# First edge stage of a two-layer graph network: tiles of 128 edges made disjoint in pairs, GpSimd's scatters issued in pairs

## The edit

`across` marks, for each pair of tiles, which edges of the first have the key of which edge of the second. A further product per pair adds the second tile's values to the first tile's sums; edges of the second tile whose key stands in the first are sent to the spare row. GpSimd then issues the two scatters of a pair directly one after the other, and waits for landed scatters only ahead of a pair. The order of a batch on GpSimd was T T S0 T T S1 G G S2 G G S3 (T: target gather, G: source gather, S: scatter) and is T T S0 S1 T T G G S2 S3 G G.

```diff
@@ -238,6 +238,8 @@
         parts_ready = sem("parts_ready")
         rows_psum = sem("rows_psum")
         same_ready = sem("same_ready")
+        across_ready = sem("across_ready")
+        pair_ready = sem("pair_ready")
         hot_ready = sem("hot_ready")
         earlier_ready = sem("earlier_ready")
         count_ready = sem("count_ready")
@@ -531,7 +533,7 @@
             def scatter(b, u, j):
                 before, = counts(pool, 16 * (J * b + j))
                 pool.wait_ge(const_pool, CONSTS)
-                if is_past(b, 1) or j > 0:
+                if (is_past(b, 1) or j > 1) and j % 2 == 0:
                     pool.wait_ge(added, before)
                 nc.gpsimd.indirect_dma_start(
                     x1, bass.IndirectOffsetOnAxis(ap=r_idx[u][:, j:j + 1], axis=0),
@@ -546,19 +548,16 @@
                     pool.wait_ge(sum_ready, i - 1)
                     pool.wait_ge(sidx_ready, i - 1)
                     scatter(i - 2, u, 0)
+                    scatter(i - 2, u, 1)
                 if fetch:
                     gather(i + 2, u, (J + 2, J + 3))
-                if add:
-                    scatter(i - 2, u, 1)
-                if fetch:
                     sources_may_be_gathered(i + 2)
                     gather(i + 2, u, (0, 1))
                 if add:
                     scatter(i - 2, u, 2)
+                    scatter(i - 2, u, 3)
                 if fetch:
                     gather(i + 2, u, (2, 3))
-                if add:
-                    scatter(i - 2, u, 3)
 
             for b in range(2):
                 targets_may_be_gathered(b)
@@ -831,6 +830,10 @@
                 nc.vector.tensor_tensor(same[:], ps_a[:, 0:512].rearrange("p (j e) -> p j e", j=J),
                                         edge_f[:, 0:J].unsqueeze(2).to_broadcast([P, J, P]), ALU.is_equal
                                         ).then_inc(same_ready, 1)
+                by_pair = edge_f[:, 0:J].rearrange("p (k i) -> p k i", i=2)
+                nc.vector.tensor_tensor(across[:], ps_a[:, 0:512].rearrange("p (k i e) -> p k i e", i=2, e=P)[:, :, 0],
+                                        by_pair[:, :, 1].unsqueeze(2).to_broadcast([P, J // 2, P]), ALU.is_equal
+                                        ).then_inc(across_ready, 1)
                 if is_past(b, 1):
                     dve.wait_ge(o_psum, b)
                 nc.vector.tensor_scalar(type_hot[:], ps_a[0:TR, 512:1024], type_of_row[:], None, ALU.is_equal
@@ -838,9 +841,15 @@
                 dve.wait_ge(same_ready, b + 1)
                 nc.vector.tensor_tensor(earlier[:], same[:], lower[:].unsqueeze(1).to_broadcast([P, J, P]), ALU.mult
                                         ).then_inc(earlier_ready, 1)
+                dve.wait_ge(across_ready, b + 1)
+                nc.vector.tensor_reduce(pair_count[:], across[:], AX.X, ALU.add).then_inc(pair_ready, 1)
                 dve.wait_ge(earlier_ready, b + 1)
                 nc.vector.tensor_reduce(count[:], earlier[:], AX.X, ALU.add).then_inc(count_ready, 1)
-                dve.wait_ge(count_ready, b + 1)
+                odd = count[:].rearrange("p (k i) -> p k i", i=2)[:, :, 1]
+                dve.wait_ge(pair_ready, b + 1)
+                dve.wait_ge(count_ready, 2 * b + 1)
+                nc.vector.tensor_tensor(odd, odd, pair_count[:], ALU.add).then_inc(count_ready, 1)
+                dve.wait_ge(count_ready, 2 * b + 2)
                 nc.vector.scalar_tensor_tensor(moved[:], count[:], 0.0, edge_f[:, J:2 * J], ALU.is_gt, ALU.mult
                                                ).then_inc(moved_ready, 1)
                 dve.wait_ge(moved_ready, b + 1)
@@ -1375,13 +1384,17 @@
             def tile_sums(b):
                 pe.wait_ge(o_ready, b + 1)
                 pe.wait_ge(same_ready, b + 1)
+                pe.wait_ge(across_ready, b + 1)
                 if exists(b + 2):
                     pe.wait_ge(soft, 8 * (b + 2) + 1)
                 else:
                     pe.wait_ge(hot_ready, b + 1)
                 for j in range(J):
                     last = nc.tensor.matmul(ps_a[:, P * j:P * (j + 1)], same[:, j, :], out_e[:, j, :],
-                                            start=True, stop=True)
+                                            start=True, stop=(j % 2 == 1))
+                    if j % 2 == 0:
+                        nc.tensor.matmul(ps_a[:, P * j:P * (j + 1)], across[:, j // 2, :], out_e[:, j + 1, :],
+                                         start=False, stop=True)
                 last.then_inc(sum_psum, 1)
 
             def body(i, u):
```

## What the kernel has to compute

```python
h = jnp.maximum(_layernorm(x, axis=-1), 0.0)
# first layer, _L0_gnn_ref (edge = (src, dst))
Q = (h @ Wq.T + bq).reshape(-1, 8, 32); K = ...; V = ...
scores = jnp.einsum('ehd,egd->ehg', Q[src], K[tgt]) * scale
attn = jax.nn.softmax(scores, axis=-1)
msg = jnp.einsum('ehg,egd->ehd', attn, V[tgt]).reshape(-1, 256)
out_e = (msg + edge_emb[edge_types]) @ Wo.T + bo
x = x + jax.ops.segment_sum(out_e, src, num_segments=50000)
# second layer, _L1_gnn_ref
h = jnp.maximum(_layernorm(x, axis=-1), 0.0)
hr = jnp.einsum('nd,rdo->rno', h, weight)
agg = jax.ops.segment_sum(hr[edge_type, src], dst, num_segments=50000)
x = x + jax.nn.relu(agg + h @ self_loop_weight + bias)
```

## Where the time went without the edit

| | |
|---|---|
| time, median of 3 runs | 3854.02 us (3842.34 to 3854.03) |
| profiled execution: its own time | 3855.79 us |
| its span in the trace | 3854.0 us |
| TensorE busy | 2830.3 us (73%) |
| VectorE busy | 2768.0 us (72%) |
| ScalarE busy | 2670.1 us (69%) |
| GpSimd busy | 2720.1 us (71%) |
| GpSimd, gathers of the first edge stage | 787.5 us, 784 of 1004 ns |
| GpSimd, scatters of the first edge stage | 335.9 + 320.1 us, 2 x 196 of 1714 and 1633 ns |
| chain of waits by engine | issue 37%, GpSimd 29%, DMA 11%, VectorE 9%, TensorE 7%, ScalarE 5% |

### One profiled run, no edit

One profiled execution on the slowest core, in us unless ns is written; L12 is line 12 of the kernel. 1 busy time (PEld: TensorE's weight loads), 2 busy tenths in 40 slices (PEclk: granted clock), 3 DMA queues, 4 the chain that ended last, 5 costly groups with the idle time before them and its releaser, 6 DMA issues.

```text
span 3854.0 us, 114356 instructions
## 1 busy us (share of the span) xinstructions
PE 2830.3 (73%) x41360; PEld 2027.8 (53%) x41360; DVE 2768.0 (72%) x6872; ACT 2670.1 (69%) x6035; POOL 2720.1 (71%) x2142
## 2 busy tenths in 40 slices
PE   0058888889898888888886028778777888776576
PEld 0047777777777777777775014334343434343565
DVE  6656666667666666666673877777777777776798
ACT  6857777777777777777774976666666666665676
POOL 3447777777777777777774548888888888887332
PEclk9999999999999999999997559999999999998888
DMA  9924444344444444444443963333333333332787
GB/s 349 415 93 85 85 80 85 80 87 84 84 86 85 86 83 83 87 82 81 85 87 56 323 222 40 40 41 41 41 41 41 41 41 41 41 41 34 251 288 262
DMA packets 395873, 413.78 MB, mean 107 GB/s; under 512 B 66026, under 2 KB 319743, under 8 KB 395828
## 3 DMA queue, kind: packets, MB, share of 16 engines
q0 software_dynamic: 150528, 128.58, 22.9%
q1 hardware_dynamic: 242026, 282.65, 21.8%
q10 hardware_dynamic: 3274, 2.02, 0.2%
HBM read 181.75 MB, written 179.85 MB: 94 GB/s over the span
## 4 chain that ended last, share of the span: by engine, by line
issue 37%; POOL 29%; DMA 11%; DVE 9%; PE 7%; ACT 5%; SPq 1%; POOLq 1%; ACTq 1%; DVEq 0%
POOL hg L513 11%; POOL agg L598 8%; POOL x L536 6%; POOL hg L581 3%; DMA hg<-h,g_idx 2%; DVE stats L665 2%; DMA agg<-summed_b,s_idx_b 2%; PE psum L1284 2%; DMA a_blk<-in_x 1%; DMA agg<-summed,s_idx 1%; ACT vT L1058 1%; DMA k_blk<-x 1%; ACT a_turned L1058 1%; ACT own_sc L1058 1%; DMA a_blk<-x 1%
## 5 line engine op out<-in xcount | busy, mean ns | idle before, releaser
L513 POOL DMA_INDIRECT hg<-h,g_idx x784 | 787.5, 1004 | 255.6 <-issue 247.2
L491 POOL TENSOR_TENSOR rstd<-var_e,minus_half 128x7 f32<-128x7 f32 x168 | 248.7, 1480 | 378.3 <-DVE var_e L672 288.9
L1450 PE MATMUL psum<-w_rel,hTs 128*128 128x512 f32 x784 | 407.6, 645 | 106.4 <-DVE own_sc L960 97.6
L581 POOL DMA_INDIRECT hg<-h,g_idx x392 | 391.3, 998 | 131.0 <-issue 124.9
L1124 ACT COPY k_blk<-psum 32x1024 f32<-32x1024 f32 x392 | 393.2, 1003 | 85.6 <-PE psum L1284 72.1
L799 DVE TENSOR_TENSOR q_tok<-psum,bq_cols 128x512 f32<-128x512 f32 x196 | 126.3, 686 | 432.5 <-PE psum L1284 432.4
L1450 PE MATMUL psum<-w_rel,hTd 128*128 128x512 f32 x784 | 382.9, 611 | 67.6 <-DVE own_sc L960 55.7
L1111 ACT COPY a_blk<-a_turned 32x1024 f32<-32x1024 f32 x392 | 409.1, 1044 | 9.4
L536 POOL DMA_INDIRECT x<-summed,s_idx x196 | 335.9, 1714 | 103.3 <-issue 66.8
L536 POOL DMA_INDIRECT x<-summed_b,s_idx_b x196 | 320.1, 1633 | 97.8 <-issue 72.6
L598 POOL DMA_INDIRECT agg<-summed,s_idx x196 | 313.6, 1600 | 73.1 <-issue 56.7
(11 more groups left out here) (200 smaller groups left out, 7800.8 us busy)
## 6 DMA issues: line engine op xcount, KB each, us to landing
m_dense<-m_strip SPq DMA_DIRECT2D x1568, 32.0 KB
agg<-b_self SPq DMA_DIRECT2D x98, 256.0 KB
k_blk<-x SPq DMA_DIRECT2D x56, 448.0 KB, 4.6
a_blk<-x SPq DMA_DIRECT2D x56, 448.0 KB, 4.8
hg<-h,g_idx POOLq DMA_INDIRECT x1176, 2.6
k_blk<-in_x SPq DMA_DIRECT2D x28, 448.0 KB, 8.1
x<-k_blk SPq DMA_DIRECT2D x28, 448.0 KB, 8.4
h<-own_sc SPq DMA_DIRECT2D x28, 448.0 KB, 4.4
```

What stands on the lines that cost most here:

```text
L491: nc.gpsimd.tensor_tensor(rstd[:, part], var_e[:, part], minus_half[:, part], ALU.pow).then_inc(s.rstd, 1)
L513: nc.gpsimd.indirect_dma_start(hg[:, 2 * J * u + s, :], None, h1, bass.IndirectOffsetOnAxis(ap=g_idx[:, 2 * J * u + s:2 * J * u + s + 1], ...
L581: nc.gpsimd.indirect_dma_start(hg[:, J * u + j, :], None, h2, bass.IndirectOffsetOnAxis(ap=g_idx[:, J * u + j:J * u + j + 1], axis=0)).the ...
L1450: last = nc.tensor.matmul(y[:, 512 * a:512 * (a + 1)], r_T[u][:, P * j:P * (j + 1)], w_rel[:, 4 * a:4 * (a + 1), :].rearrange("p r o -> p ...
```

## Expected

The prediction took GpSimd to bound the first edge stage: 1.5 us of new idle time less 0.35 us of dropped waits, 1.15 us a batch times 98 batches, 113 us slower, gave 3965 us, range 3895 to 4025.

## Timing with the edit

The edit cost 7.7% of the run time.

The changed kernel took 4152.91 us (median of 4 runs, 4145.34 to 4157.76), the kernel before 3854.03 us in the same session: a ratio of 1.0775, 95% interval [1.0738, 1.0811]. It is slower by 299 us, where 111 us had been forecast (3965 us, range 3895 to 4025). The direction was right and the size was not.

A forecast was written before the change was run, and what follows sets the result against it.

The forecast's parts named there:

- What bounds the stage: In the first edge stage GpSimd sets the pace, issuing eight gathers and four scatters a batch almost without a break, 18.75 us each.
- The main cause: GpSimd's new order leaves only two target gathers between the last source gather and the next first scatter; net loss 1.15 us a batch.
- This ring: Last source gather, transposes, sums, ScalarE's copy, next batch's first scatter: a closed loop, so about 1.5 us is lost every batch.
- the wait per batch, "about 1.5 us": Ahead of a batch's first scatter: GpSimd arrives 3.85 us after the last source gather's start, the sums only at 5.4 us.
- the sums, with two products more: On TensorE, behind the source transposes: two more products at 0.27 us each make the sums come later.
- hardly waits: Before the change, the first scatter starts 5.77 us after the last source gather's start, with the sums in SBUF after 4.85 us.
- delays no landing: The pair of scatters ahead of the last gathers may delay their landing a little, which only adds; no size given.
- The dropped waits, "at most about 0.35 us a batch", 34 us: GpSimd's waits for the previous scatter's landing: dropping them gains at most about 0.09 us x 4 a batch.
- VectorE's added work "hidden": VectorE's extra comparison and reduction were taken to cost nothing, since VectorE idles elsewhere.

## Review

### Why the prediction was right in direction and wrong in size

**What bounds the stage: right.** The prediction took GpSimd as the engine that sets the pace before. After the change its queue still holds the loss, now with a wait for TensorE and ScalarE in every batch: the changes of its busy and idle time in the stage add up to 296 us of the 299 us lost.

**The main cause: right as a mechanism.** The prediction said that the new order leaves only two target gathers between a batch's last source gather and the first scatter of the next batch, while the sums for this scatter come behind TensorE's transposes of just that gather's data. This ring is the cause. The idle time ahead of scatters rose from 201 to 444 us, 243 us of the 299. With GpSimd's old order put back and everything else of the change left in, the kernel took 1.0055 times the time of the kernel before instead of 1.0775 times. With the last source gathers moved ahead of the second pair of scatters it was 1.0067, and with GpSimd's order as changed but the sums computed ahead of the transposes 1.0106. Three different ways to loosen the ring each took back 6.7 to 7.2 of the 7.75 points.

**The step that failed: the wait per batch, "about 1.5 us".** Ahead of the first scatter of a batch GpSimd idled 3.36 us on average against 0.62 before (600 to 1600 us), 2.7 us more. The prediction had the sums ready 5.4 us after the gather's start; the scatter started 7.3 us after it. On average over this window the way is made up so:

| us | forecast | measured |
|---|---|---|
| gather's start to the start of the transposes | 2.61 | 3.05 |
| to the start of the sums | 0.49 | 0.57 |
| the sums, with two products more | 1.6 | 2.08 |
| to the end of ScalarE's copy | 0.7 | 0.7 |
| copy's end to the scatter's start | 0 | 0.90 |
| sum | 5.4 | 7.3 |

- The largest omission is the last row. The prediction saw the copy end at 1004.48 us and the scatter start at 1005.40, took from this that the scatter "hardly waits", and counted nothing between the two. But this time is no slack: in the changed kernel, where GpSimd certainly waits for this copy, the same 0.90 us pass. With 1.18 us on average between the two before the change, the ring had 0.3 us of slack then, where the prediction's reading gives 0.9.
- The sums with the two products were put at 1.6 us, at the full clock, and at that clock they took 1.5 us. On average they took 2.08 us, because in 17 of 45 batches they ran wholly at the granted clock of 0.50 (1.2 GHz), in 2.72 us, and in 8 partly. TensorE now idles 2.2 us a batch ahead of the transposes, where it idled 0.6 us before and the sums ran at the full clock in 48 of 54 batches. By the Trainium skill ("TensorE: Matmul & The Clock Gate", section "What's actually happening") the lower clock is the default, and activity releases it; the trace agrees in the direction, with 0.50 more often behind the longer wait. A stall that the order made thus lengthened the way that made the stall. In the 20 batches at full clock the way from gather to scatter took 6.70 us and the batch 21.1 us, in the 17 at the lower level 7.82 and 23.0. How much of the kernel's time is the clock's alone wasn't settled: the batches can differ in more than the clock, and both kernels that filled TensorE's idle time with products of no use lost more by other means (48 of them: 5023.91 us; 8: 4433.69 us).
- The gather's start to the transposes: 0.44 us over the one batch that the prediction read, 0.3 us over the average before (2.75 us). The last gather itself got longer, 1.36 us against 1.05; from its end to the transposes it took 1.66 us against 1.70. So the pair of scatters that now stands ahead of the last gathers delays no landing, which the prediction had held possible.
- Leaving out the two products took 2.8 points off (about 108 us). So in this ring TensorE's work counts, although TensorE is idle for over 2 us a batch ahead of the source transposes alone. This is more than the products' own time: without them the idle time fell to 0.8 us, and the sums ran at full clock in 41 of 47 batches.

A batch took 22.05 us in this window where the forecast makes 19.9 (18.75 + 1.15). Of the 2.15 us between them, 1.9 are this way's, and the rest lies in the other part of the batch.

**The dropped waits, "at most about 0.35 us a batch", 34 us: right as a bound, too high as a size.** The prediction spread the idle time over all four scatters, but the waits were dropped ahead of the second and the fourth alone. There the idle time fell from 41.1 + 38.7 to 29.9 + 29.9 us in the whole stage, 20 us. Most of the rest was ahead of the first scatter, which waits for the sums.

**A term that the prediction didn't have: GpSimd's gathers got longer.** Gathers 81.6 us more, scatters 26.3 us less, together 55 us of the 299. A gather beside neither of the two VectorE operations named below took 0.94 to 1.02 us, and some gathers took up to 2.16. From 600 to 1600 us, 76 of 546 gathers and scatters were over 0.2 us longer than their usual time (0.95 and 1.60 us), and 74 of these ran beside one of two VectorE operations, `earlier` or `a_tok`, which each read two tensors from SBUF; before, it was 31 of 643, and 30 of these beside such an operation. For example, from the timeline of the changed kernel:

```profile
1018.83 2.10 POOL L515 DMA_INDIRECT hg<-h,g_idx  x1 [0.30 <-issue]
1019.37 0.67 DVE L842 TENSOR_TENSOR earlier<-same,lower 128x512 f32<-128x512 f32 x1
```

The Trainium skill ("GPSIMD Engine Reference", section "Specifications") says that GpSimd's SBUF interfaces are shared with VectorE and lists instructions with two SBUF inputs as a source of contention; the trace agrees. The lengths agree as well: 68 of the 74 ended 0.82 to 0.90 us after the VectorE operation did, as in the rows above (2.10 us long, 0.89 us after the end of `earlier`), which is nearly what a gather takes alone. Both operations were there before the change, and as many gathers and scatters ran beside them then (154 of 643; now 146 of 546). What changed is when in the operation GpSimd's instruction starts, and only about half of the overlaps do harm now; what decides this wasn't worked out. The kernel with the sums ahead of the transposes shows this term alone: 110 us more of gathers, 28 us less of scatters and 28 us less idle ahead of them, 54 us in the stage, and 1.06% slower in the whole. With GpSimd's old order put back it fell on the scatters, which took 59 us more than before. That the overlap makes them long is read from the traces; it wasn't tested by a run of its own.

**VectorE's added work "hidden": nearly.** With the old order, products, comparisons and reductions together cost 0.55% (21 us), less than the 59 us by which the scatters got longer. Whether VectorE's added operations moved the two that do the harm wasn't tested.

### What to carry to other kernels

Before reordering the queue of the engine that sets the pace, write down for every item it waits for how long ago its earliest input was issued by that same engine; moving an item over the last one of these shortens a ring, and the loss comes back in every turn. Price such a ring from one event's start to the next one's start, with the time from a producer's end to the consumer's start in it, and don't call that time slack unless the consumer was held by something else. Where the ring makes TensorE idle, price its work there at both clocks (1.5 and 2.7 us here for the same products), and when two orders are possible look for the engine on which the dependent item can be moved forward instead.

### What was unexpected of the hardware

- From the end of ScalarE's copy to the start of the GpSimd scatter that waits for it, 0.90 us passed on average in each of four kernels in which it surely waited (the changed one, without the products across tiles, with 48 and with 8 products of no use).
- Gathers of the same shape took up to 2.16 us beside VectorE operations with two SBUF inputs, where 217 gathers beside none of the two took 0.94 to 1.02 us. The long ones ended 0.82 to 0.90 us after the VectorE operation in 68 of 74 cases.
- With eight products more per batch in TensorE's loop the queue that loads instructions carried 400 packets instead of 21, and TensorE stood still for 7 us on average in 17 of 40 batches.
- TensorE's clock fell to its lower level although TensorE was never idle for more than 2.7 us at a stretch (600 to 1600 us).
- 16 float32 products of 128x32 by 128x128 spread over four quarters of the array took 1.08 us, 0.07 us each; 48 into one quarter and one place in PSUM took 10.64 us, 0.22 us each.
